# Interleaved query products, and feed-forward's element work without GpSimd

### What does this kernel compute?

```python
# cross-attention
q = (x @ Wq).reshape(b, n, HEADS, DIM_HEAD)
k = (context @ Wk).reshape(b, m, HEADS, DIM_HEAD)
sim = jnp.einsum('bihd,bjhd->bhij', q, k) * SCALE
attn = jax.nn.softmax(sim, axis=-1)
...
# feed-forward of layer 0
def float2fix(x, mantissa_bits):
    s = jnp.float32(2.0 ** mantissa_bits)
    q = jnp.round(x * s) / s
    return x + jax.lax.stop_gradient(q - x)
def pwlin_gelu_basic(x, mantissa_bits_in, mantissa_bits_out):
    xq = float2fix(x, mantissa_bits_in)
    y = jnp.interp(xq, _PWL_X, _PWL_Y)
    y = jnp.where(xq > 4.0, xq, jnp.where(xq < -4.0, jnp.float32(0.0), y))
    return float2fix(y, mantissa_bits_out)
h = jnp.einsum('bsd,df->bsf', x, w1) + b1
h = float2fix(h, MANT_BITS)
h = pwlin_gelu_basic(h, MANT_BITS, MANT_BITS)
h = float2fix(h, MANT_BITS)
out = jnp.einsum('bsf,fd->bsd', h, w2) + b2
```

### What was edited?

Queries: the projection of pair j + 1 is put between the products of pairs j - 1 and j. The four products of a pair alternate between its two heads, which lie on opposite halves of the partitions, each in a bank of its own with its own release. The early scores stand behind the last products. In layer 0 VectorE makes the first two casts of the first context batch after the first pair's subtractions, and the other three after the last pair's; before, all five stood ahead of the queries.

Feed-forward: GpSimd's two subtractions go to VectorE, one of them merged with the subtraction of the constant that ScalarE made; the rounding of the total goes from VectorE to ScalarE, as two additions; the hidden tile has four buffers in another tensor; the last operation lags three tiles, not two.

Units: the last rest of the unit before goes ahead of the context's rests.

```diff
+        def products_of(j):
+            return [(2 * j + i, c) for c in range(2) for i in range(2)]
         def queries_tensor(pe, L):
...
+            def absorb(j):
                 pe.wait_ge(x_qT, L.j0 + j + 1)
-                if h >= 2:
-                    pe.wait_ge(L.wA, 2 * (h - 1))
-                    pe.wait_ge(L.wV, 2 * (h - 1))
-                for c in range(2):
-                    i = pe.matmul(q_bank(h, c), L.wk[o:o + 64, j, c * P:(c + 1) * P],
-                                  L.xq[o:o + 64, j, :], start=True, stop=True)
-                    i.then_inc(L.w, 1)
+                for n, (h, c) in enumerate(products_of(j)):
+                    o = 64 * (h % 2)
+                    if j:
+                        pe.wait_ge(L.wV, 4 * (j - 1) + n + 1)
+                    pe.matmul(PS[:, 4 + n, :], L.wk[o:o + 64, j, c * P:(c + 1) * P],
+                              L.xq[o:o + 64, j, :], start=True, stop=True).then_inc(L.w, 1)
+            project(0)
+            for j in range(L.np):
+                if j + 1 < L.np:
+                    project(j + 1)
+                absorb(j)
+            pe.wait_ge(x_qT, L.j0 + L.np)
+            for n in range(4):
+                scores(pe, L, 0, 0, 0, True, n)
...
         def queries_scalar(s, L):
...
+            query(0)
+            for j in range(L.np):
+                if j + 1 < L.np:
+                    query(j + 1)
+                for n, (h, c) in enumerate(products_of(j)):
+                    s.wait_ge(L.w, 4 * j + n + 1)
+                    s.copy((L.qb6 if c else L.qa6)[:, :, j, 0, h % 2, :],
+                           PS[:, 4 + n, :].rearrange("p (b q) -> p b q", b=B)).then_inc(L.wA, 1)
         def queries_vector(v, L):
...
+                if L is L0 and j == 0:
+                    for part in (0, 1):
+                        context_head(v, L0, 0, 0, part)
+            if L is L0:
+                for part in range(2, SPLITS):
+                    context_head(v, L0, 0, 0, part)
...
                     if prev:
                         rests(v, L, k - 1, 2)
+                        rests(v, L, k - 1, 3)
                     for part in CONTEXT_AT[n].get(s_ % n, ()):
...
                     if prev:
-                        rests(v, L, k - 1, 3)
                         denominators(v, L, k - 1)
...
+            def rounded_less(f):
+                s.wait_ge(LN["f_y"], f + 1)
+                s.activation(fb(f, F_Y), fb(f, F_Y), ACT.Identity, bias=round_c).then_inc(LN["f_z"], 1)
+                s.wait_ge(LN["f_z"], 2 * f + 1)
+                s.activation(fb(f, F_Y), fb(f, F_Y), ACT.Identity, bias=less_c).then_inc(LN["f_z"], 1)
             hidden(0)
-            for f in range(NF):
+            for f in range(NF + 2):
                 if f + 1 < NF:
                     hidden(f + 1)
-                s.wait_ge(LN["f_v"], f + 1)
-                if f:
-                    s.wait_ge(LN["f_e"], f)
-                s.activation(fb(f, F_E), fb(f, F_B), ACT.Identity, bias=nstep).then_inc(LN["f_x"], 1)
...
+                if f >= 2:
+                    rounded_less(f - 2)
         def ffn_vector(v):
...
+                if 0 <= f - 1 < NF:
+                    v.wait_ge(LN["f_v"], f)
+                    vmark(v.scalar_tensor_tensor(out=fb(f - 1, F_C), in0=fb(f - 1, F_B), scalar=STEP,
+                                                 in1=fb(f - 1, F_C), op0=ALU.subtract, op1=ALU.subtract))
+                if 0 <= g < NF:
+                    v.wait_ge(LN["f_g"], g + 1)
+                    less = vmark(v.tensor_tensor(fb(g, F_D), fb(g, F_G0), fb(g, F_D), ALU.subtract))
...
-                if g >= 0:
-                    v.wait_ge(vch, total)
-                    less = vmark(v.tensor_scalar(fb(g, F_Y), fb(g, F_Y), ROUND, ROUND + 1024.0,
-                                                 ALU.add, ALU.subtract))
...
-        def ffn_gpsimd(g_):
-            for f in range(NF):
-                g_.wait_ge(LN["f_x"], f + 1)
-                g_.tensor_tensor(fb(f, F_C), fb(f, F_E), fb(f, F_C), ALU.subtract).then_inc(LN["f_e"], 1)
-                g_.wait_ge(LN["f_g"], f + 1)
-                g_.tensor_tensor(fb(f, F_D), fb(f, F_G0), fb(f, F_D), ALU.subtract).then_inc(LN["f_d"], 1)
```

More of the change, by code:

```diff
@@ L109, in perceiver @@
         gel1 = small[:, 57:58]
-        nstep = small[:, 58:59]
+        round_c = small[:, 58:59]
+        less_c = small[:, 59:60]
         s_ident = sem("s_ident")
@@ L371, in context_rests, with project @@
                                      cr[:, lo:hi, 0:CD], ALU.subtract).then_inc(L.prep, 1)
-        def q_bank(h, c):
-            return PS[:, 4 + 2 * (h % 2) + c, :]
-        EARLY = {0: 3, B: 5}
+        def products_of(j):
+            return [(2 * j + i, c) for c in range(2) for i in range(2)]
         def queries_tensor(pe, L):
             pe.wait_ge(x_wqk, 48 * (L.layer + 1))
-            for j in range(L.np):
+            def project(j):
                 if j >= 2:
@@ L387, in queries_tensor @@
                 i.then_inc(x_q, 1)
[L388 to L393, removed]
-                pe.wait_ge(x_qT, L.j0 + j + 1)
-                if h >= 2:
-                    pe.wait_ge(L.wA, 2 * (h - 1))
-                    pe.wait_ge(L.wV, 2 * (h - 1))
-                for c in range(2):
-                    i = pe.matmul(q_bank(h, c), L.wk[o:o + 64, j, c * P:(c + 1) * P],
-                                  L.xq[o:o + 64, j, :], start=True, stop=True)
-                    i.then_inc(L.w, 1)
+            def absorb(j):
+                pe.wait_ge(x_qT, L.j0 + j + 1)
+                for n, (h, c) in enumerate(products_of(j)):
[4 more added lines that the diff above has]
+                              L.xq[o:o + 64, j, :], start=True, stop=True).then_inc(L.w, 1)
@@ L403, in queries_scalar, with query @@
+            project(0)
[6 more added lines that the diff above has]
+                scores(pe, L, 0, 0, 0, True, n)
         def queries_scalar(s, L):
             s.activation(small[:, 80:81], eps_c, ACT.Exp)
-            for j in range(L.np):
+            def query(j):
                 s.wait_ge(x_q, L.j0 + j + 1)
                 s.activation(L.xq[:, j, :], PS[:, j % 2, :], ACT.Copy, scale=0.125).then_inc(x_qT, 1)
[L408 to L412, removed]
@@ L414, in queries_vector @@
-        def queries_vector(v, L):
[L415 to L420, removed]
+            query(0)
[6 more added lines that the diff above has]
+                           PS[:, 4 + n, :].rearrange("p (b q) -> p b q", b=B)).then_inc(L.wA, 1)
@@ new lines, in queries_vector @@
+        def queries_vector(v, L):
+            for j in range(L.np):
+                for n, (h, c) in enumerate(products_of(j)):
+                    q6 = L.qb6 if c else L.qa6
+                    v.wait_ge(L.wA, 4 * j + n + 1)
+                    v.tensor_tensor(q6[:, :, j, 1, h % 2, :], PS[:, 4 + n, :].rearrange("p (b q) -> p b q", b=B),
+                                    q6[:, :, j, 0, h % 2, :], ALU.subtract).then_inc(L.wV, 1)
+                if L is L0 and j == 0:
[4 more added lines that the diff above has]
+                    context_head(v, L0, 0, 0, part)
@@ L465, in scores @@
                 if n == 0:
-                    pe.wait_ge(s_memset, 10)
+                    pe.wait_ge(s_memset, 11)
                     pe.wait_ge(L.wA, 8)
@@ L1121, in perceiver @@
         fbuf = QA[:, 0:16 * T].rearrange("p (i n) -> p i n", i=16)
-        F_C, F_B, F_G0, F_D, F_Y, F_O, F_N, F_E = (0, 3), (3, 2), (5, 2), (7, 2), (9, 1), (10, 2), (12, 3), (15, 1)
+        nbuf = A[:, 0:4 * T].rearrange("p (i n) -> p i n", i=4)
+        F_C, F_B, F_G0, F_D, F_Y, F_O = (0, 3), (3, 2), (5, 2), (7, 2), (9, 2), (11, 2)
         def fb(f, place):
@@ L1129, in fb @@
             return fbuf[:, first + f % copies, :]
-        for k in ("f_w", "f_b1", "f_h", "f_a", "f_v", "f_g", "f_d", "f_n", "f_u", "f_x", "f_e"):
+        for k in ("f_w", "f_b1", "f_h", "f_a", "f_v", "f_g", "f_y", "f_z", "f_n", "f_u"):
             LN[k] = sem(k)
@@ L1160, in hidden @@
                 s.wait_ge(LN["f_h"], f + 1)
[L1161 to L1164, removed]
+                if f >= 4:
+                    s.wait_ge(LN["f_n"], f - 3)
+                s.activation(nbuf[:, f % 4, :], PS[:, (0, 1, 6, 7)[f % 4], :], ACT.Identity, bias=b1_c[:, f:f + 1],
+                             scale=256.0).then_inc(LN["f_a"], 1)
+            def rounded_less(f):
[3 more added lines that the diff above has]
+                s.activation(fb(f, F_Y), fb(f, F_Y), ACT.Identity, bias=less_c).then_inc(LN["f_z"], 1)
             hidden(0)
-            for f in range(NF):
+            for f in range(NF + 2):
                 if f + 1 < NF:
                     hidden(f + 1)
-                s.wait_ge(LN["f_v"], f + 1)
-                if f:
-                    s.wait_ge(LN["f_e"], f)
-                s.activation(fb(f, F_E), fb(f, F_B), ACT.Identity, bias=nstep).then_inc(LN["f_x"], 1)
```

(51 more changed lines are left out.)

### What did one profiled run look like?

The page is one execution under the profiler, slowest core; times in us unless marked ns, Lnnn a source line. Parts: engine busy times, 40 slices in busy tenths (PEclk is TensorE's granted clock), DMA queues, the critical chain, the costliest instruction groups (busy, mean ns, idle before and its releaser), DMA issues.

```text
span 1278.5 us, 27461 instructions
## 1 busy us (share of the span) xinstructions
PE 1174.7 (92%) x10914; PEld 963.7 (75%) x10914; DVE 848.3 (66%) x1533; ACT 747.0 (58%) x1290; POOL 211.5 (17%) x186
## 2 busy tenths in 40 slices
PE   5799999999996599999999999999999978899998
PEld 2488888887563344799999999999999646587887
DVE  4578888886548824677777777777766363665654
ACT  3467677776244343566666666666656434276765
POOL 4100000000214200000000000000020012288885
PEclk8799999999997776999999999999999986999999
DMA  5933333330500000030303030305010300167773
GB/s 144 314 94 91 92 91 91 91 91 2 156 1 0 0 1 1 2 91 1 92 2 92 2 91 2 91 2 149 1 29 10 98 2 1 54 207 203 214 205 111
DMA packets 75255, 96.22 MB, mean 75 GB/s; under 512 B 7792, under 2 KB 67200, under 8 KB 75136
## 3 DMA queue, kind: packets, MB, share of 16 engines
q1 hardware_dynamic: 72064, 86.14, 23.9%
q0 software_dynamic: 3072, 8.39, 2.5%
HBM read 93.47 MB, written 1.05 MB: 74 GB/s over the span
## 4 chain that ended last, share of the span: by engine, by line
PE 69%; DVE 12%; POOL 9%; issue 5%; DMA 2%; ACT 2%; SPq 0%; DVEq 0%; POOLq 0%; ACTq 0%
PE PS L483 27%; PE PS L535 7%; PE PS L537 7%; PE PS L539 7%; POOL CX L1538 5%; POOL CR L1588 4%; PE PS L399 4%; PE PS L917 2%; PE PS L792 2%; DVE CR L349 2%; PE PS L513 1%; PE PS L943 1%; PE PS L385 1%; DMA rawR<-ctx_dram 1%; PE PS L786 1%
## 5 line engine op out<-in xcount | busy, mean ns | idle before, releaser
L483 PE MATMUL PS<-QA,CX 128*128 128x256 f16 x1872 | 314.5, 278 | 4.7 <-DVE QB L418 3.0
L535 PE MATMUL PS<-CR,A 128*128 128x193 f16 (+1 forms) x1248 | 307.1, 246 | 6.6 <-DVE A L626 6.6
L537 PE MATMUL PS<-CR,A 128*128 128x192 f16 (+1 forms) x1248 | 309.5, 248 | 0.0
L539 PE MATMUL PS<-CR,A 128*128 128x193 f16 (+1 forms) x1248 | 305.0, 244 | 0.0
L483 PE MATMUL PS<-QB,CX 128*128 128x256 f16 (+1 forms) x1248 | 243.6, 278 | 0.0
L483 PEld LDWEIGHTS PS<-QA,CX 128*128 128x128 f16 x1872 | 186.3, 100 | 33.9 <-ACT QB L411 5.3
L604 DVE TENSOR_TENSOR PT<-PS,PT 128x512 f32<-128x512 f32 x240 | 165.5, 690 | 54.9 <-PE PS L483 45.8
L626 DVE TENSOR_TENSOR A<-Pr,A 128x1024 f16<-128x1024 f32 x192 | 195.5, 1021 | 3.9 <-ACT A L575 3.3
L568 ACT ACTIVATE Pr<-PS 128x1024 f32<-128x1024 f32 x192 | 161.1, 865 | 47.2 <-PE PS L513 45.9
L575 ACT CAST A<-Pr 128x1024 f16<-128x1024 f32 x192 | 165.6, 888 | 0.1
L483 PEld LDWEIGHTS PS<-QB,CX 128*128 128x128 f16 (+1 forms) x1248 | 125.6, 101 | 15.5
(11 more groups left out here) (222 smaller groups left out, 1853.0 us busy)
## 6 DMA issues: line engine op xcount, KB each, us to landing
rawR<-ctx_dram SPq DMA_DIRECT2D x16, 1152.0 KB
QA<-fn_expert_gate_up_w_dram SPq DMA_DIRECT2D x64, 256.0 KB
raw<-ctxT_dram SPq DMA_DIRECT2D x16, 800.5 KB, 5.3
raw<-ctxT_dram SPq DMA_DIRECT2D x32, 400.2 KB, 7.5
QA<-L_ffn_expert_down_w_dram SPq DMA_DIRECT2D x64, 128.0 KB
QB<-L_ffn_w_dram SPq DMA_DIRECT2D x2, 1024.0 KB, 9.5
WQK<-L_xattn_Wq_dram SPq DMA_DIRECT2D x1, 1024.0 KB, 8.8
WVO<-L_xattn_Wo_dram SPq DMA_DIRECT2D x1, 1024.0 KB, 7.2
```

The lines of the kernel that those rows point to most:

```text
L483: i = pe.matmul(PSf[0:w, o:o + W2].rearrange("p (x c) -> p x c", x=2), CX[:, cx + c * 1602 + t * P:cx + c * 1602 + t * P + w], q, start=(m ...
L535: pe.matmul(pv_ps[:, x, :], head, cr[0:w, t, 0:CD + 1], start=(t == 0 and x == 0), stop=False, skip_group_check=True)
L537: pe.matmul(pv_ps[:, x, 0:CD], head, cr[0:w, t, CD + 1:2 * CD + 1], start=False, stop=False, skip_group_check=True)
L539: i = pe.matmul(pv_ps[:, x, :], rest, cr[0:w, t, 0:CD + 1], start=False, stop=(t == KT - 1), skip_group_check=True)
```

### What were the times without the change?

| what | value |
|---|---|
| median of 3 runs | 1281.97 us (1276.24 to 1283.89) |
| the profiled execution, its span | 1280.35 us, 1278.5 us |
| TensorE, VectorE, ScalarE, GpSimd busy | 92%, 66%, 58%, 17% |
| granted TensorE clock, 20 to 45 us (queries of layer 0) | 0.66 |
| the same, 60 to 300 us (units of layer 0) | 0.99, TensorE busy 229.56 of 240 |
| the same, 380 to 420 us (feed-forward in it) | 0.77 |
| the same, 460 to 500 us (queries of layer 1) | 0.66 |
| the same, 560 to 600 us (units of layer 1) | 1.00, TensorE busy 39.98 of 40 |
| load of layer 0's second context batch issued | 31.13 us |
| ten score matmuls at 2.4 GHz, 494.37 to 495.46 us | 0.11 us each |

### What was expected?

TensorE was taken to be nearly full in cross-attention's units, and chains between engines to set the time elsewhere. Savings of 26 + 5 + 12 + 1 = 44 us off 1282 gave 1238 us, 8 times in 10 between 1220 and 1258.

### Did it help?

Faster: a run takes 1.5% less time than it did.

The changed kernel takes 1261.72 us in the median of 4 runs (1258.55 to 1264.45); the kernel before, beside it, 1281.13 us. The ratio is 0.985, with a 95% interval of 0.981 to 0.989: some 19 us faster, where 44 were forecast. The profiled execution has a span of 1261.0 us, 17.5 less than before.

What follows compares the result with a forecast made beforehand.

Steps and rivals of the forecast that it cites:

- Layer 1's queries: Layer 1's query stretch: projections mixed with products and banks released singly cut 61.8 us to 35.6, if the clock stays up.
- Layer 0: Layer 0's four query pairs: 5 us saved, with the second context batch's load about 4 us later.
- The units' moved rest: In the cross-attention units, placing the last rest earlier was to save 1 us.
- Feed-forward: Feed-forward loop: rounds fall from 6.32 to 4.7 us; eight rounds save 13, longer lag costs 1, net 12.
- five such and three of 0.41: VectorE's new feed-forward round: five two-input operations (0.69 us each without GpSimd) and three of 0.41 us, 4.7 us.
- ScalarE's five operations: Feed-forward round: ScalarE's five operations, 0.7 us each, fit in the new 4.7 us round.
- the longer lag: Feed-forward: the last operation's greater lag was to cost 1 us against the 13 saved.
- The rival that the forecast priced: Feed-forward: ScalarE's two roundings keep rounds at 6.4 us, part of a combined 1284 us case; no separate chance given.

### Why was the prediction wrong?

The forecast was 1238 us, made of 26 us from layer 1's queries, 5 from layer 0, 12 from feed-forward and 1 from the units. The measured time is 1261.7, outside its range of 1220 to 1258.

- **Layer 1's queries, 26 us forecast: 23.1 measured, by the mechanism forecast as far as the trace shows.** With projections between the products, TensorE's idle time in the stretch falls from 4.45 us to 0.63, the eight records of a pair take 1.99 us in seven of eight pairs, as only the first eight of a burst did before, and the granted clock rises from 0.69 to 0.94. A pair was forecast at 3.9 us and took 3.83; the shortfall is the stretch's start at the low clock (6.01 us for the first two projections) and the last pair's wait. What the projections in between, the banks released one by one and the alternation of the two heads each gave was not tried apart.
- **Layer 0, 5 us forecast: 4.5 measured up to feed-forward, known to some 2 us.** Two more kernels with the same code up to there came out 6.2 and 2.6 us ahead of the kernel before. The queries are done much earlier, but the first unit waits for the second context batch, whose load goes out 5.1 us later than before; of the gain, 3.6 us are left at the first unit's cast.
- **The units' moved rest, 1 us forecast: not to be told from noise.** TensorE's 6.6 us of waiting ahead of the attention products are gone, but layer 1's units take 492.6 and 492.1 us in two kernels with the old order and 492.2, 491.8 and 492.0 in three with the new one. It was not tried alone.
- **Feed-forward, 12 us forecast as a gain: 10.0 us lost. This is the step that failed.** A round of its loop handles one tile: a first product on TensorE, ScalarE's bias, element work, and a second product with a tile finished earlier. The forecast said that "the new round has five such and three of 0.41: 4.7 us" on VectorE, that ScalarE's five operations fit in it, and that the longer lag costs 1 us once. The operations are as cheap as it said, but the round was summed engine by engine and TensorE was left out: it executes in program order and has two products in each round. The lag of the element work grew from two tiles to three; the second product still came three tiles behind the first. So it waits for an operation of the same round, the next first product stands behind it, and the next round's VectorE work behind that: rounds of 9.5 to 10.4 us, in place of 6.32.

The main cause is this closed ring through TensorE, and it is shown from both sides. With only the second product moved one tile later in the changed kernel, three of four rounds fall to 4.40 us (the other, with TensorE at a low clock, to 5.74), feed-forward from 67.45 to 47.0 us and the kernel to 1243.3 us, inside the range forecast; feed-forward is then 10.4 us shorter than in the kernel before, near the 12 forecast. With only that product moved one tile earlier in the kernel before, whose element work is the old one, rounds grow from 6.32 to about 12 us and the kernel to 1306.7 us. With the new queries and the old feed-forward, feed-forward takes 57.4 us and the kernel 1247.2. In the changed kernel the loss sits in four rounds: VectorE's last operations start at 390.18, 400.05, 409.55, 419.97 and 430.30 us, 40.1 us from first to last; with the later product four rounds take 18.9 us.

The rival that the forecast priced, ScalarE's roundings inside the loop, cost 0.3 us a round where the ring is open. The clock has a part in the size: in one round, from the second product's start to ScalarE's bias, the ring took 6.4 us, with products of 3.78 and 2.75 us; the two products, 1.99 and 1.88 us at 2.4 GHz where the ring is open, would be near 4 us. By that estimate the closed ring would still last some 8 us at the full clock.

On TensorE's order the Trainium skill, "TensorE: Matmul & The Clock Gate", section "The mechanism", says that matmuls start and end strictly in program order; the changed kernel's trace agrees: the first product starts at 413.87, just as the second product, which had held it back since 410.29, runs out.

On VectorE's gain from GpSimd's absence the Trainium skill, "SBUF — State Buffer", section "SBUF: two separate sides", says that the port pair which the two engines share is locked for a whole instruction, also by a VectorE operation with two inputs in SBUF against a GpSimd operation that reads SBUF. The traces agree in direction: the same two-input operation takes 1.75 us beside GpSimd's subtractions and 0.69 without them.

### What carries over to other kernels?

When an operation in a software pipeline is moved a round later, move every in-order consumer of it by as much, or check that what stands behind that consumer is not needed for the next round. Sum a round not only by each engine's busy time but along each chain that comes back to its own start. And when TensorE's clock is low in a stretch, ask first what it waits for: filling the waits with work that was to be done anyway gave both the time and the clock.

### What did the runs show of the hardware?

The granted clock followed the order of the work alone. In feed-forward the same products were run at 0.70 with the ring closed (pauses of about 4 us each round) and at 1.00 with it open (pauses of 0.65 to 2.41 us); in layer 1's query stretch, with the same matmuls in another order, the clock went from 0.69 to 0.94. The idle time of a stretch alone does not tell its clock: by the profile the old query stretch had 0.69 with TensorE idle for 4.45 of 61.77 us, the open loop 1.00 with 7.85 of 24. What decided between the two was not tried.

Products of 64 rows that lie on opposite halves of the partitions overlap: eight records of 512 columns took 1.99 us where the two heads alternate without a wait, and four records of 128 rows and as many columns, in the projections beside them, took 1.98.
